# Down products of five FFN units in fp32 from an unsplit h

### Which function is being tuned?

```python
shared = silu(xf @ Ws_up) @ Ws_down
aff = xf @ centroids.T                      # 64 experts
_, idx = top_k(aff + expert_biases, 8)
w = sigmoid(take_along_axis(aff, idx, 1))
w = w / (sum(w) + 1e-08)
cw = zeros((T, E)).at[arange(T)[:, None], idx].add(w)
h = silu(einsum('td,edf->etf', xf, W_up))   # f = 64
y = einsum('etf,efd->etd', h, W_down)
routed = einsum('etd,te->td', y, cw)
x = x + 0.5 * (shared + routed)
```

### Which lines change?

Units 11 to 15 of an F1 item (`WHOLE`) keep `h` unsplit: VectorE writes it to `h0`, a ring in the place of `hhi`, with the wait for the ring that ScalarE's copy had; ScalarE makes no `hhi` and neither GpSimd nor VectorE an `hlo` for them. TensorE makes their down products as one fp32 matmul a chunk with `w1d`, the unsplit down weights of these units, which five transfers write over the high parts in `w1hi` once the weights have been split. GpSimd keeps the low parts of units 6, 7, 9 and 10, VectorE those of 0 to 5, 8 and 16.

```diff
--- before.py
+++ after.py
@@ -57,12 +57,15 @@
 
 PHASES = ("F0", "A0", "F0", "F1", "A1", "F1")
 LAST = len(PHASES) - 1
-POOL_LO = (6, 7, 9, 10, 11, 13, 14, 15)
+POOL_LO = (6, 7, 9, 10)
+WHOLE = (11, 12, 13, 14, 15)
 
 
 def takes(kind, c):
 
 
+    if kind == "F1" and c in WHOLE:
+        return dict(act="act", h="dve")
     if kind == "F1":
         return dict(act="act", h="dve", hi="act", lo="pool" if c in POOL_LO else "dve")
     return dict(act="act", h="act")
@@ -291,6 +294,7 @@
         r = region_b()
         w1hi = place("w1hi", [P, NC1, 256], F32R, r)
         w1lo = place("w1lo", [P, NC1, 256], F32R, r)
+        w1d = place("w1d", [P, NC1, 256], F32, region_b())
 
         x = place("x", [P, TILES, D], F32)
         stage = place("stage", [P, STAGES, PIECE], F32)
@@ -407,6 +411,7 @@
         dma_x = [sem("dma_x0"), sem("dma_x1")]
         dma_stage = [sem(f"dma_stage{i}") for i in range(STAGES)]
         dma_down = [sem(f"dma_down{i}") for i in range(NC0 // DOWN0)]
+        dma_w1d = sem("dma_w1d")
         dma_out = sem("dma_out")
 
         consts_made = sem("consts_made")
@@ -568,6 +573,11 @@
             sp.dma_start(sel[:], sel_in[0:96, 0:2048].rearrange("p (c k) -> p c k", c=16)).then_inc(dma_const, 16)
             for i in range(P0[1], len(pieces)):
                 piece_in(i)
+
+            sp.wait_ge(w_lo, P1[1])
+            for c in WHOLE:
+                sp.dma_start(w1d[:, 2 * c - 1:2 * c + 1, P:2 * P],
+                             w1_in.rearrange("p (c k) -> p c k", k=256)[:, 2 * c - 1:2 * c + 1, P:2 * P]).then_inc(dma_w1d, 16)
 
             sp.wait_ge(down_done.sem, down_done.at(3, 0, 0))
             sp.dma_start(wo1[:], wo1_in.rearrange("(c p) d -> p c d", p=P)).then_inc(dma_a1, 16)
@@ -832,7 +842,7 @@
                         act_of(ph, it, c, ACT.Silu)
                     if c == (0 if is_ffn(preceding(ph, it)) else 1):
                         cwt_of(ph, it)
-                    if c >= 1:
+                    if c >= 1 and c - 1 not in WHOLE:
                         hi_of(ph, it, c - 1)
                     prepare(ph, it, c)
                     if attention_behind(ph, it):
@@ -1159,9 +1169,15 @@
                 g, n = slot(ph, it, c), width(ph, c)
                 dve.wait_ge(*act_made.at(g))
 
-                if "lo" in TAKES[g - HR]:
-                    dve.wait_ge(*lo_made.at(g - HR))
                 h, r = h_f[:, g % HR, 0:n], r_f[:, g % RR, 0:n]
+                if c in WHOLE:
+
+                    dve.wait_ge(down_done.sem, down_done.at(ph, it, c + 1 - RING))
+                    h = h0[:, g % RING, 0:n]
+                else:
+                    before = max((b for b in range(g % HR, g, HR) if "lo" in TAKES[b]), default=None)
+                    if before is not None:
+                        dve.wait_ge(*lo_made.at(before))
                 if c == 0:
                     ins = nc.vector.tensor_copy(h, r)
                 else:
@@ -1180,7 +1196,7 @@
                         for name, i in A1.early_at(c - 2):
                             if name == "QK":
                                 qk_of(ph + 1, 0, i)
-                    if c >= 1 and c - 1 not in POOL_LO:
+                    if c >= 1 and c - 1 not in POOL_LO + WHOLE:
                         lo_of(ph, it, c - 1)
                 if attention_behind(ph, it):
                     mask_of(ph + 1, A1, 0, 0)
@@ -1386,7 +1402,9 @@
 
             def down(ph, it, c):
                 s, kind = slot(ph, it, c), PHASES[ph]
-                pe.wait_ge(*(h_made if kind == "F0" else lo_made).at(s))
+                pe.wait_ge(*(lo_made if "lo" in TAKES[s] else h_made).at(s))
+                if (ph, it, c) == (3, 0, WHOLE[0]):
+                    pe.wait_ge(dma_w1d, 16 * len(WHOLE))
                 if (ph, it) == (0, 0) and 2 * c % DOWN0 == 0:
                     pe.wait_ge(dma_down[2 * c // DOWN0], 16)
                 if c == 0:
@@ -1402,6 +1420,8 @@
                     start, stop = c == 0 and n == 0, c == UNITS[kind] - 1 and n == len(chunks) - 1
                     if kind == "F0":
                         mm = nc.tensor.matmul(acc_of(it), w0d[:, ch, :], h0[:, s % RING, cols], start=start, stop=stop)
+                    elif c in WHOLE:
+                        mm = nc.tensor.matmul(acc_of(it), w1d[:, ch, P:2 * P], h0[:, s % RING, cols], start=start, stop=stop)
                     else:
                         mm = three(acc_of(it), w1hi[:, ch, 128:256], w1lo[:, ch, 128:256], hhi[:, s % RING, cols],
                                    hlo[:, s % RING, cols], start=start, stop=stop)
```

### What did one profiled run look like?

One profiled execution on the slowest core, in us unless ns is written; L12 is line 12 of the kernel. 1 busy time (PEld: TensorE's weight loads), 2 busy tenths in 40 slices (PEclk: granted clock), 3 DMA queues, 4 the chain that ended last, 5 costly groups with the idle time before them and its releaser, 6 DMA issues.

```text
span 403.0 us, 8122 instructions; the slowest of 8 cores (398.8 to 403.0 us)
## 1 busy us (share of the span) xinstructions
PE 366.4 (91%) x2724; PEld 319.0 (79%) x2724; DVE 232.1 (58%) x805; ACT 289.0 (72%) x699; POOL 145.9 (36%) x246
## 2 busy tenths in 40 slices
PE   2499999999999988999999898899799989798996
PEld 2399999986776668999998898899576656797996
DVE  4733234037646754364455887846868665878753
ACT  3488888768776557988887576676869775686773
POOL 2620412015434442360300453254657650244153
PEclk9999999999999999999999998999789989999999
DMA  7982014000000000342001000000000000000000
GB/s 177 314 222 64 2 39 112 6 2 1 2 2 2 1 2 10 109 116 82 20 2 28 0 2 0 2 1 2 1 3 2 2 0 2 0 2 1 15 2 13
DMA packets 8139, 13.77 MB, mean 34 GB/s; under 512 B 1345, under 2 KB 4418, under 8 KB 8098
## 3 DMA queue, kind: packets, MB, share of 16 engines
q1 hardware_dynamic: 8098, 13.26, 11.4%
HBM read 12.99 MB, written 0.26 MB: 33 GB/s over the span
## 4 chain that ended last, share of the span: by engine, by line
PE 70%; DVE 15%; ACT 6%; issue 5%; POOL 3%; DMA 1%; DVEq 0%; ACTq 0%; POOLq 0%
PE bank L1404 15%; PE bank L1294 12%; PE bank L1295 10%; PE bank L1296 10%; PE bank L1634 4%; DVE h_f L1169 4%; PE bank L1657 3%; PE bank L1600 3%; PE bank L1505 2%; PE bank L1623 2%; PE bank L1341 2%; DVE hlo L1123 2%; PE bank L1625 2%; DVE masked L1198 2%; DVE xn L980 2%
## 5 line engine op out<-in xcount | busy, mean ns | idle before, releaser
L757 ACT ACTIVATE r_f<-bank 128x512 f32<-128x512 f32 (+1 forms) x140 | 82.0, 586 | 20.6 <-PE bank L1296 19.5
L1404 PE MATMUL bank<-h,w0d 128*128 128x256 f32 x288 | 74.1, 379 | 0.4 <-ACT acc_sb L711 0.4
L773 ACT ACTIVATE hhi<-h_f 128x512 fp32r<-128x512 f32 (+1 forms) x68 | 42.1, 618 | 35.1 <-DVE h_f L1169 34.3
L863 ACT ACTIVATE probs<-masked,negmax 128x128 f32<-128x128 f32 (+1 forms) x128 | 53.5, 421 | 19.1 <-DVE negmax L1198 18.6
L684 POOL TENSOR_SCALAR probs<-probs,rsums 128x128 f32<-128x128 f32 (+1 forms) x128 | 51.2, 413 | 43.4 <-DVE rsums L1212 43.0
L1169 DVE TENSOR_TENSOR h_f<-bank,r_f 128x512 f32<-128x512 f32 x64 | 43.9, 689 | 34.9 <-PE bank L1505 31.8
L1198 DVE CUSTOM_DVE_ANT_0 masked<-bank,consts 128x128 f32<-128x128 f32 (+1 forms) x128 | 36.0, 319 | 46.8 <-PE bank L1625 46.5
L633 POOL TENSOR_TENSOR hlo<-h_f,hhi 128x512 fp32r<-128x512 f32 x32 | 42.0, 1316 | 50.5 <-ACT hhi L773 50.5
L1404 PEld LDWEIGHTS bank<-h,w0d 128*128 128x128 f32 x288 | 49.2, 189 | 4.7 <-ACT h L765 0.8
L607 POOL TENSOR_TENSOR rstd<-var,nhalf 128x2 f32<-128x2 f32 x12 | 10.6, 880 | 112.7 <-DVE var L975 112.7
L1294 PE MATMUL bank<-xehi,w0hi 128*128 128x256 f32 x128 | 46.9, 366 | 2.9 <-DVE xelo L1116 2.9
(11 more groups left out here) (158 smaller groups left out, 887.1 us busy)
## 6 DMA issues: line engine op xcount, KB each, us to landing
stage<-in_w SPq DMA_DIRECT2D x16, 384.0 KB, 3.5
w0d<-in_w0d SPq DMA_DIRECT2D x6, 384.0 KB, 6.7
stage<-in_wqkv SPq DMA_DIRECT2D x4, 384.0 KB, 9.1
wout<-in_wout SPq DMA_DIRECT2D x1, 512.0 KB, 6.6
sel<-in_sel SPq DMA_DIRECT2D x1, 384.0 KB, 11.0
stage<-in_wa SPq DMA_DIRECT2D x1, 384.0 KB, 5.0
x<-in_x SPq DMA_DIRECT2D x2, 128.0 KB, 4.9
stage<-in_w SPq DMA_DIRECT2D x1, 256.0 KB, 4.2
```

Source lines behind the costliest of these rows:

```text
L757: nc.scalar.activation(r_f[:, g % RR, 0:n], bank[g % UPB][:, 0:n], func).then_inc(act_made.by(g), 1)
L773: nc.scalar.activation(hhi[:, g % RING, 0:n], h_f[:, g % HR, 0:n], ACT.Copy).then_inc(hi_made.by(g), 1)
L863: ins = nc.scalar.activation(dst, src, ACT.Exp, bias=negmax[:, u % PR, t:t + 1], scale=-1.0, accum_out=sums[:, u % PR, t:t + 1])
L1404: mm = nc.tensor.matmul(acc_of(it), w0d[:, ch, :], h0[:, s % RING, cols], start=start, stop=stop)
```

### How fast was the old version?

| what | value |
|---|---|
| time, median of 3 runs | 404.6 us (404.28 to 405.01) |
| the profiled execution's own time, and its span on the slowest core | 404.75 us, 403.0 us |
| TensorE matmul busy | 366.4 us (91%) |
| ScalarE, VectorE, GpSimd busy | 289.0, 232.1, 145.9 us |
| low parts on GpSimd, 32 of 128x512 | 42.0 us, mean 1316 ns |
| high parts on ScalarE, 68 of them (+1 form) | 42.1 us, mean 618 ns |
| VectorE cast `parts<-e_b` at 239.17 us | 0.35 us |
| granted TensorE clock, 220 to 233, 233 to 246, 246 to 259 us | 1.00, 0.90, 0.96 |

### What was predicted before the run?

TensorE was taken to bound the second layer's FFN items, apart from waits for gate parts. Fp32 price 3.3, less waits 3.3, clock 1.6 and gate copy 0.4, gave -2.0 us: 402.6 us, range 400.6 to 405.2 us.

### Faster or slower?

The kernel now needs 0.59% less time.

| | before | after |
|---|---|---|
| time, median of 7 runs each | 404.44 us (403.64 to 405.85) | 402.13 us (401.17 to 402.94) |
| ratio after / before | | 0.9941, 95% interval 0.9925 to 0.9957 |
| span of the slowest core in the profiled execution | 403.0 us (core 4) | 399.4 us (core 3) |
| spans of all eight cores | 398.8 to 403.0 us | 396.5 to 399.4 us |

A forecast was written before the change was run, and what follows sets the result against it.

The forecast's parts named there:

- TensorE's waits for the last gate part go: Layer 2 FFN: with parts earlier than either wait, TensorE's 1.9 and 1.4 us idle go, 3.3 us gained.
- The parts come 2.4 us earlier, three quarters of it from GpSimd's hold on VectorE: VectorE's gate chain: 0.6 us from unit 12's subtraction, 0.9 us each from GpSimd's subtractions of units 11 and 13.
- An fp32 down unit costs TensorE 0.16 us more than a split one, 3.3 us in all: Layer 2 down products: 0.86 us against 0.70 us a unit, over 20 units, +3.3 us.
- The clock would not fall behind the first wait, worth 1.6 us: TensorE behind the 1.9 us wait: some 17 passes no longer take 0.21 us in place of 0.12, 1.6 us gained.
- ScalarE's earlier gate copy, 0.4 us: Gate chain: ScalarE copies the gates earlier, perhaps 0.4 us gained.
- The feared other side: TensorE's clock falls anyway, waits only half removed as another VectorE step ends last: 406.2 us; slower by over 0.2%: 0.12.

### Why was the prediction right, and which of its terms were off?

The forecast was 402.6 us, 2.0 us faster; the kernel took 402.13 us, 2.4 us faster. The main cause of the outcome: VectorE's chain of routing steps, whose last results are the gate parts, ended 2.7 us earlier, 2.0 us of it because GpSimd's subtractions for units 11 and 13 no longer held VectorE up. So TensorE lost four waits, two for the gate parts and two for ScalarE's copy of the gates behind them, worth 5.2 us, and paid 2.9 us for the fp32 down products; 5.2 - 2.9 = 2.3 us (outside the attention stretch, on a core at full clock).

**TensorE's waits for the last gate part go. Right.** They were 1.9 and 1.4 us, and both are 0. With only the low parts of units 11 to 15 left out of the kernel before, and TensorE's passes kept in number, it took 399.54 us: 5.3 us gained with nothing paid.

**The parts come 2.4 us earlier, three quarters of it from GpSimd's hold on VectorE. Right, a little more, 2.7 us.** In the slowest core before and the slowest core after, the chain's `h_f` of unit 12 starts at 237.06 us in both, and the last cast at 243.07 us before and 240.37 us after. Before, VectorE's and GpSimd's timelines, 229 to 246 us:

```profile
237.85 1.21 DVE L1096 TENSOR_TENSOR e_b<-e_sig,e_s 128x128 f32<-128x128 f32 x1
...
239.17 0.35 DVE L1098 CAST parts<-e_b 128x128 bf16<-128x128 f32 x1
...
243.07 0.23 DVE L1106 CAST parts<-e_sig 128x128 bf16<-128x128 f32 x1
...
237.62 1.29 POOL L633 TENSOR_TENSOR hlo<-h_f,hhi 128x512 fp32r<-128x512 f32 x1 [2.76 <-ACT hhi L773]
```

`e_b` lost 0.92 us (1.21 against 0.29), the first cast 0.12, the second 1.07 (1.29 against 0.22), the subtraction of unit 12 another 0.60: 2.7 us, of which 2.0 us, the first and the third, run beside GpSimd's subtractions for units 11 and 13. That this is one engine blocking the other is shown twice: with two GpSimd subtractions, whose results nobody reads, put into the changed kernel it took 403.24 us, 0.8 us more by the ratios, and a VectorE step of 0.29 us took 1.43 us; with only the low parts of units 11 and 13 left out of the kernel before it took 400.29 us, 4.4 us gained, and both waits for the parts were gone. In that kernel one wait for ScalarE's gate copy stayed, 0.56 us, and it goes only where unit 12's low part is left out as well. The Trainium skill, page "SBUF — State Buffer", section "Who interferes with whom", says that a VectorE instruction with two SBUF inputs, or one in a two-port mode, which a cast can enter, contends with a GpSimd instruction that reads SBUF, and that the later one blocks until the first is through. The trace agrees: the held product began behind GpSimd's subtraction and ended 0.15 us after it (239.06 after 238.91 us), the held cast 0.09 us after it (242.72 after 242.63 us).

**An fp32 down unit costs TensorE 0.16 us more than a split one, 3.3 us in all. Right per unit, a little too much in all.** The price was taken from an fp32 unit of layer 0, 0.86 us, and held for layer 1, 0.86 or 0.87 us. A unit step went from 1.63 to 1.80 us. Twenty times 0.16 us is 3.2 us, not the 3.3 us of the sum. Between the changed kernel and the one with the five low parts left out and no fp32 products the difference is 2.9 us, for 19 of the 20 units. Put alone into the kernel before, the fp32 products made it 406.23 us, 1.2 us slower: 1.0 us of the price went into waits that stay, and why another 0.8 us does not show in the time is open. The Trainium skill, page "FP8 and Floating Point Precision", section "TensorE Precision Notes", says that true fp32 takes four passes through the array. The trace comes near it: one such product of 256 columns costs 0.43 us (0.87 us for two), and four passes at the 0.117 us of a split product would be 0.47 us.

**The clock would not fall behind the first wait, worth 1.6 us. The term was mis-sized.** It was read from core 4, where passes took 0.21 us in place of 0.12 us behind the wait; 17 passes of 0.09 us are 1.5 us, not 1.6 us. Only cores 4 and 5 of the eight had a lower granted clock there: 0.51 on core 4 from 243.6 to 247.0 us, near the lower of the two levels, 1.2 GHz in place of 2.4 GHz. TensorE had just stood idle for 1.9 us. On the other six it stayed at 1.00 in the same place behind the same wait. And it cost those two 0.8 us in the stretch, 35.9 against 35.1 us, since the slower TensorE then no longer met the wait for ScalarE's gate copy. In the changed kernel no core shows it in its one profiled execution, which can't tell how often it would. Nor does any core where the fp32 products alone were put in and the wait was still 1.7 us, so that the fall hangs on the wait is not shown.

**ScalarE's earlier gate copy, 0.4 us. Mis-sized the other way.** On cores at full clock TensorE had waited for it twice behind the parts, 0.56 and 0.58 us, 1.1 us in all, both gone. The slowest core, from which I read, had only the second, for the reason just given.

**The forecast held no term for what a wait costs beside its idle time.** Leaving out the low parts took 2.1 us out of a stretch whose one wait showed 1.92 us, and 1.5 us out of one that showed 1.36 us. There the idle time of the trace starts when the last matmul's modelled pipeline has ended, about 0.15 us after the next could have followed (0.28 us for a pass that gives way to the next after 0.12 us). The stretches with the two waits for the gate copy lost 0.6 and 0.9 us for 0.56 and 0.58 us shown; where the 0.3 us beside the last of them comes from is open. Four waits make 4.4 us of idle and some 5.2 us of time.

So a gain that did not come on most cores (1.6 us for the clock) was made good by two that were too small or missing (0.7 us for the gate copy, 0.8 us beside the idle time) and by a price 0.4 us too high. The mechanism was right in its two large parts; that the sum was right to 0.4 us is luck.

**The feared other side,** the clock falling all the same and the waits only half gone, 406.2 us, did not come: on the slowest core of the changed kernel VectorE's parts were ready at 240.6 us and TensorE came for them at 241.5 us, a slack of 0.9 us, with the granted clock at 1.00.

### What carries over to other kernels?

Before making work cheaper in arithmetic, look at which of it collides: most of the gain here came from taking two GpSimd subtractions out of a chain of short VectorE steps, and moving the low parts of units 11, 13, 14 and 15 to VectorE, one line, gave 402.08 us, the same, without fp32 products. Where a dearer form buys an engine free of a wait, use it only in the units that stand in that chain: with three units in fp32 in place of five the kernel took 401.3 us, 1.2 us less by the ratios. A term read from the slowest core alone should be held against the other seven before it enters a sum.

### What did the runs show of the hardware?

- A GpSimd subtraction of 128x512 in fp32 (1.3 us) stretches a short VectorE step from 0.22 or 0.29 us up to 1.2 to 1.4 us, even when it works on other data; a held product ends 0.15 us after it, a held cast 0.09 us. VectorE's products that read a bank in PSUM (`h_f`, 0.68 to 0.69 us) do not grow: the one at 245.08 us in the kernel before runs beside GpSimd's work from 244.64 us on and takes 0.69 us.
- The granted clock is not a fixed consequence of a wait: behind the same 1.9 us of idle TensorE it fell on two cores, to 0.51 over 3.4 us, and not on six. In the attention stretch it fell on every core of every kernel, for different lengths; on core 4 of the kernel before it was 0.62 from 287 to 296 us.
- The two waits for the gate parts cost their idle time and about 0.15 us: 2.1 us for 1.92 us shown, 1.5 us for 1.36 us.
